# An attention pipeline with the value products four units behind the scores instead of two

## The edit

The area of the second weights gets room for two more homes for squares, so the first three attentions have six and the fourth keeps four. In those three the values follow the scores by four units, with two pairs of values left over behind the last scores instead of one; the fourth keeps its lag of two. Since the new homes lie in the area of the second weights, their load waits until the third attention's value products are done.

```diff
-        def squares(u):
-            return prob[:, u % 4, :, 0:unit_width(u)]
+        def squares(b, u):
+            home = u % homes(b)
+            area = prob[:, home, :, :] if home < 4 else spare[:, home - 4, :, :]
+            return area[:, :, 0:unit_width(u)]
...
+        spare = w2[:, at:at + 4 * N].rearrange("p (a h n) -> p a h n", a=2, h=2)
+        at += 4 * N
         assert at <= E * HC * D
+
+        def homes(b):
+            return 6 if b < B - 1 else 4
...
             sp.wait_ge(row_done, B)
             sp.wait_ge(conv_done, 2 * B)
+            sp.wait_ge(av_done, NU * (B - 1))
             sp.dma_start(w2[:], t["w2"]).then_inc(s_w2, 16)
...
-                    if n >= 4 or b > 0:
-                        act.wait_ge(av_done, NU * b + n - 3)
-                    nc.scalar.activation(squares(n), score_bank(b, n)[:, :, 0:unit_width(n)], ACT.Square,
+                    if n >= homes(b) or b > 0:
+                        act.wait_ge(av_done, NU * b + n - homes(b) + 1)
+                    nc.scalar.activation(squares(b, n), score_bank(b, n)[:, :, 0:unit_width(n)], ACT.Square,
                                          bias=ones[:, 0:1], scale=0.25).then_inc(sq_done, 1)
...
-                for n in range(0, NU + 2, 2):
+                lag = homes(b) - 2
+                for n in range(0, NU + lag, 2):
                     if n < NU:
                         scores(n)
                         scores(n + 1)
...
-                    if n == NU and b < B - 1:
+                    if n == NU + lag - 2 and b < B - 1:
                         pe.wait_ge(sq_done, NU * b + NU - 2)
                         pe.wait_ge(xn_ready, b + 2)
                         turned_chunks(ring[0], xn, xt_done)
-                    if n > 0:
-                        values(n - 2)
+                    if n >= lag:
+                        values(n - lag)
```

More of the change, by code:

```diff
@@ L586, in attend @@
                     if len(UNITS[n][1]) == 1:
-                        diag, heads = squares(n)[:, :, 0:P], [[0, PAIR]]
+                        diag, heads = squares(b, n)[:, :, 0:P], [[0, PAIR]]
                     else:
-                        diag = squares(n).rearrange("p h (k n) -> p h k n", n=P)[:, :, ::2, :]
+                        diag = squares(b, n).rearrange("p h (k n) -> p h k n", n=P)[:, :, ::2, :]
                         heads = [[0, PAIR], [0, 2]]
@@ L1510, in values @@
                                 last = nc.tensor.matmul(att[g % 2][QUAD * q:QUAD * q + QUAD, P * j:N],
-                                                        va[:, j, h, :], squares(u)[:, i, at:at + N - P * j],
+                                                        va[:, j, h, :], squares(b, u)[:, i, at:at + N - P * j],
                                                         start=(j == 0), stop=(j == 3))
                     last.then_inc(av_done, 2)
-                for n in range(0, NU + 2, 2):
+                lag = homes(b) - 2
+                for n in range(0, NU + lag, 2):
                     if n < NU:
```

## The program it belongs to

```python
h = _L0_tok_ref(x, ...)                       # conv, relu, pool, 2-D DFT, norm: 4 x 512 x 192
h = h + _L0_attn_ref(_layernorm(h), Wq, Wk, Wv, Wo)
h = h + _L0_ffn_ref(_layernorm(h), ...)       # 8 experts, top 1; scan over tokens

# inside the attention, phi(x) = [1, x/2, x (x) x / (4 sqrt 2)], so
# phi(q).phi(k) = 1 + s/4 + s*s/32 = ((s/4 + 1)^2 + 1) / 2   with s = q.k
kv = jnp.cumsum(k[..., None, :] * v[..., :, None], axis=2)      # causal
num = jnp.einsum('bhlD,bhldD->bhld', q, kv)
den = jnp.einsum('bhlD,bhlD->bhl', q, jnp.cumsum(k, axis=2)) + EPS
y = num / den[..., None]
```

## The kernel as it stood

| | before |
|---|---|
| median of 3 runs | 422.3 us (422.19 to 423.77) |
| profiled execution, time / span | 422.88 us / 421.1 us |
| TensorE (PE) busy | 365.9 us, 87% |
| VectorE (DVE) busy | 272.2 us, 65% |
| ScalarE (ACT) busy | 149.8 us, 36% |
| GpSimd (POOL) busy | 108.0 us, 26% |
| chain that ended last, by engine | PE 63%, DVE 17%, ACT 6%, issue 6% |
| last value products of attentions 1 to 3 begin | 95.89, 149.67, 201.63 us |
| first gather of expert rows in the chain | 262.32 us |

### Profiler output for the unedited kernel

The page is one execution under the profiler, slowest core; times in us unless marked ns, Lnnn a source line. Parts: engine busy times, 40 slices in busy tenths (PEclk is TensorE's granted clock), DMA queues, the critical chain, the costliest instruction groups (busy, mean ns, idle before and its releaser), DMA issues.

```text
span 421.1 us, 7868 instructions
## 1 busy us (share of the span) xinstructions
PE 365.9 (87%) x2752; PEld 258.3 (61%) x2753; DVE 272.2 (65%) x858; ACT 149.8 (36%) x299; POOL 108.0 (26%) x141
## 2 busy tenths in 40 slices
PE   7996799889898898978998998889799999998273
PEld 4482277336383364743675536788698999887251
DVE  5699995960387993896033388747456556665883
ACT  1001021773116832077433461454334433341000
POOL 1079000430004410043101243301544433431100
PEclk9999889999998999999996899989999999999555
DMA  8668303000000000095003002210421121113504
GB/s 273 191 187 305 101 0 100 2 4 2 0 2 0 2 2 1 2 382 168 2 0 90 0 2 76 80 34 9 154 64 51 47 54 46 44 53 55 170 3 149
DMA packets 21571, 30.58 MB, mean 73 GB/s; under 512 B 9876, under 2 KB 18132, under 8 KB 21028
## 3 DMA queue, kind: packets, MB, share of 16 engines
q1 hardware_dynamic: 17812, 24.02, 17.8%
q0 software_dynamic: 2208, 5.29, 4.3%
q10 hardware_dynamic: 1520, 0.86, 0.7%
HBM read 24.20 MB, written 5.96 MB: 72 GB/s over the span
## 4 chain that ended last, share of the span: by engine, by line
PE 63%; DVE 17%; ACT 6%; issue 6%; DMA 3%; POOL 3%; DVEq 1%; ACTq 0%; POOLq 0%
PE upper L1660 10%; PE ring L1494 6%; PE upper L1510 6%; PE ring L1646 6%; ACT probs L661 4%; PE ring L1401 4%; PE ring L1650 4%; POOL probs L591 3%; PE ring L1407 2%; PE upper L1566 2%; PE upper L1573 2%; PE ring L1382 1%; PE upper L1330 1%; PE ring L1461 1%; PE ring L1345 1%
## 5 line engine op out<-in xcount | busy, mean ns | idle before, releaser
L591 POOL TENSOR_SCALAR_AFFINE_SELECT probs<-probs 128x256 f32<-128x256 f32 (+1 forms) x72 | 41.2, 575 | 171.0 <-ACT probs L661 170.3
L661 ACT ACTIVATE probs<-ring,ones 128x768 f32<-128x768 f32 (+1 forms) x54 | 51.9, 993 | 24.2 <-PE ring L1494 16.9
L743 ACT ACTIVATE probs<-ring,qk 128x128 f32<-128x128 f32 x138 | 38.1, 377 | 55.3 <-PE ring L1650 33.1
L1660 PE MATMUL upper<-w,probs 128*128 x276 | 51.3, 337 | 2.6 <-DVE probs L1128 1.8
L1660 PEld LDWEIGHTS upper<-w,probs 128*128 128x128 f32 x276 | 45.5, 194 | 4.9 <-issue 4.6
L1494 PE MATMUL ring<-qk 32*128 32x512 f32 (+3 forms) x276 | 44.2, 534 | 3.1 <-ACT probs L661 3.1
L1510 PE MATMUL upper<-probs,va 128*32 128x512 f32 (+3 forms) x384 | 35.1, 461 | 11.8 <-POOL probs L591 11.8
L607 POOL DMA_INDIRECT ffn_by_token<-probs,target x23 | 23.0, 999 | 70.6 <-DVE probs L1136 63.5
L792 DVE SCALAR_TENSOR_TENSOR wide<-w,wdw,wide 128x1024 f32<-128x1024 f32 (+1 forms) x36 | 36.7, 1071 | 0.4
L1494 PEld LDWEIGHTS ring<-qk 32*128 32x128 f32 x276 | 20.4, 198 | 25.4 <-ACT probs L661 20.7
L1646 PE MATMUL ring<-xsT,qk 128*128 128x128 f32 x276 | 35.5, 279 | 0.6 <-DVE qk L1115 0.6
(11 more groups left out here) (337 smaller groups left out, 643.8 us busy)
## 6 DMA issues: line engine op xcount, KB each, us to landing
w<-in_w SPq DMA_DIRECT2D x1, 4608.0 KB, 14.7
w1a<-in_w1a SPq DMA_DIRECT2D x1, 3072.0 KB, 10.2
w<-in_x SPq DMA_DIRECT2D x4, 512.0 KB, 3.8
w<-in_x SPq DMA_DIRECT2D x8, 256.0 KB, 5.0
w1b<-in_w1b SPq DMA_DIRECT2D x1, 1536.0 KB, 14.6
tokens<-x_all SPq DMA_DIRECT2D x4, 384.0 KB, 8.7
x_all<-ffn_by_token SPq DMA_DIRECT2D x4, 384.0 KB, 5.2
wide<-scores_linear SPq DMA_DIRECT2D x1, 1024.0 KB, 5.1
```

The lines of the kernel that those rows point to most:

```text
L591: nc.gpsimd.affine_select(diag, diag, heads + [[1, P]], ALU.is_ge, minus_one, base=0, channel_multiplier=-1).then_inc(p_ready, 1)
L661: nc.scalar.activation(squares(n), score_bank(b, n)[:, :, 0:unit_width(n)], ACT.Square, bias=ones[:, 0:1], scale=0.25).then_inc(sq_done, 1)
L743: nc.scalar.activation(hT[slot][:, c, :], ring[slot][:, c % 2, P * (c // 2):P * (c // 2) + P], ACT.Gelu_apprx_tanh, bias=b1_col[slot][:, c ...
L1660: last = nc.tensor.matmul(att[2][:, 0:D], hT[slot][:, c, :], w2[:, bass.ds((e * HC + c) * D, D)], start=(c == 0), stop=(c == HC - 1))
```

## On the chip

New time over old: 0.987, so faster.

| | before | after |
|---|---|---|
| median, 20 executions each | 423.4 us (421.61 to 426.48) | 420.66 us (413.56 to 423.99) |
| ratio, 95% interval | | 0.987 (0.984 to 0.990) |
| profiled execution, time / span | 422.88 / 421.1 us | 420.64 / 418.8 us |
| TensorE (PE) busy | 365.9 us | 370.8 us |
| chain that ended last | PE 63%, DVE 17% | PE 66%, DVE 22% |

The kernel became faster, but by less than was forecast: 413.3 us was predicted with a range of 410.0 to 417.5, and the median is 420.66 us. Of the 7.4 us between the two, 1.1 us lie in the base, since the forecast took its 9 us off a median of three (422.3 us). The ratio leaves out executions over 1.5% above the fastest of their kernel, which are 12 of the 20 of the changed kernel and none of the kernel before, so it makes the gain look larger than it is: all 20 against all 20 give 2.7 us in the medians.

The account below looks back on a forecast made before the run. It took TensorE, though with idle gaps, as the engine in shortest supply in the three attentions. Some 3 us each, 9 us in all on the path, came off a 422.3 us median, giving 413.3 us, range 410.0 to 417.5.

Parts of the forecast that it names:

- the waits for the masks: Third attention: TensorE's 3.2 us idle ahead of the value products, ending with GpSimd's masking, goes with a lag of four units.
- the second weights cost nothing: Load of the second weights: takes 14.7 us and lands some 45 us ahead of the first gather, so nothing is lost.
- what an attention gives: Each of the first three attentions: 2.0 to 2.5 us by idle time alone, some 3 us with shorter score pairs.
- new waits for squares: Slower filling at an attention's start: scores of units 3 to 5 wait for squares of 0 to 2, about 1.2 us.
- the last term: Score pairs stretched by ScalarE's pace in each of the three attentions shorten too, up to 1 us each.
- the forecast's first two terms: Per attention: 3.2 us of waits for masks go, about 1.2 us of new waits for squares come.
- a score taking less than half a square: Filling of an attention: squares take 1.0 and 0.9 us, a score somewhat less than half of that; basis of the 1.2 us.
- all three gains lie on the path: Behind the first three attentions: some 3 us each, 9 us in all, count in full since TensorE's projection follows at once.
- its strongest way to end slower: TensorE's clock drops in the three attentions, adding 12 us against a gain of 9, giving 425 us; chance of slower 0.04.

## Looking back

### Why the prediction was wrong, and what of it was right

**Right: the waits for the masks go, and the second weights cost nothing.** In the first attention, TensorE's 3.1 us of waits for GpSimd's masks are gone, and the only wait left is 0.6 us for the first squares. The load of the second weights lands at about 213.5 us, some 60 us ahead of its first use.

**Mis-sized: what an attention gives.** The forecast took 3.2 us of waits for the masks off, put 1.2 us of new waits for squares on, and took off up to 1 us more because scores paced by ScalarE would shorten: some 3 us for each attention. From the prefix sums at the start of the first attention to those of the second, both at full clock, the time went from 51.86 to 49.82 us: 2.04 us. TensorE's idle time in it fell from 5.45 to 2.41 us, by the 3.1 us of the masks; no new wait for squares shows (0.57 us before, 0.58 us after). But its busy time rose from 46.41 to 47.41 us, where the last term had it fall. The score pairs of 384 columns did not shorten: in the second group of heads the time from their start to that of the value products behind them went from 0.86 to 1.33 us, since with the values no longer in the way the second score of a pair now stands until the square that frees its bank is done (its weight load ends a wait of 0.19 us for ScalarE). So the last term had the wrong sign, and that 2.04 us is close to the forecast's first two terms is luck, as the 1.2 us did not come as waits and about 1 us came as busy time. The 1.2 us also rested on a score taking less than half a square, read off a row that gives the mean of one product; the eight products of two scores took 1.14 us and their two squares 2.12 us, so a score takes a little over half.

**Wrong, and the main cause: that all three gains lie on the path.** The gain fell short for three reasons of like size, 2.0 us by the sizes above, 2.3 us here and 2.2 us by the clock; this one is the largest by a little and the best shown. The forecast said that TensorE's projection follows an attention at once, so that all of a gain lies on the path. The projection does follow, but the turning (transposition) of the attended rows behind it needs VectorE's eviction of the last group of heads, and beside the second attention VectorE's program has the whole convolution of the fourth sequence ahead of that eviction: 13.1 us from 139.47 us on. Before the change that eviction was done 0.35 us before TensorE came; after it, TensorE waits 2.48 us. With four of the convolution's seven taps left out, the span times its mean granted clock falls by 2.3 us (from 387.8 to 385.5 us) with the lag of four, and by nothing (393.2 and 393.3 us) with the lag of two. With the lag of four in the second attention alone the kernel takes 423.05 us against 423.4 us, a ratio of 0.999 (0.996 to 1.002). So of the three attentions only the first and the third gave their part. The second had 2.9 us to give: from its prefix sums to the next stage behind the turning, the kernels without those taps take 37.89 us with a lag of two and 34.96 us with a lag of four, both at full clock. With the eviction moved in behind the convolution's second tap and nothing left out, the same stretch is some 2 us shorter than in the changed kernel when its length is multiplied by its clock (35.1 against 37.2 us), and the mean time of the kernel is 418.2 us against 420.4 us.

**Wrong in the account, though named as a danger: the clock.** The forecast had the clock only in its strongest way to end slower, 12 us with a chance of 0.04, and none of it in the sum. Over 20 executions the clock withholds 30.8 us (span less span times clock) against 28.6 us before: 2.2 us of the missing gain. Part of it seems to lie in the new wait: in both profiles that have a wait of 2.5 us there, the changed kernel's and that of the lag of four in the second attention alone, the clock falls to half within it, and the turning takes 2.84 us where it took 1.47 us before. With a filler of zero products there the withheld part is 28.5 ± 1.0 us, but the mean time is only 1.6 ± 1.2 us lower. And the kernels without the four taps, which have no such wait, still had 31.3 ± 0.8 us withheld, so another part lies elsewhere and is not settled. What the eight profiles of this study show is that a fall begins some 5 to 6 us into an attention in 12 of 16 attentions with a lag of four (3.4 us long, three times 6.8 us), and in 4 of 8 with a lag of two (3.4 us long). About the start of the fourth attention the falls last 10.2 us in the three profiles with a lag of two in the first and third attention; with a lag of four they last 13.7 us in three of five and 10.2 us in the other two. Together that would be enough for 2 us, but the numbers are small and no run took it apart. A fall also costs more than it did: 1.58 us from the first attention to the second with a lag of four, 0.98 us with a lag of two, for 3.4 us at half clock.

The sum: 2.0 us from the first attention and about as much from the third (from its prefix sums to those of the fourth 44.76 us before, at a clock of 0.99, and 42.36 us with the eviction moved, at 1.00), 2.9 us from the second, some 7 us, where 9 were forecast; 2.3 us of that stay behind VectorE's convolution, 2.2 us are taken by the clock. That leaves 2.5 us, and 3.2 ± 0.6 us were measured between the mean times.

### What to carry to other kernels

When a stretch of one engine is shortened, look at every other engine's program over the same stretch and read how far ahead each one stands where the first next needs it. Here VectorE was ahead by 0.35 us and the gain to be made was 2.9 us, so most of it was bound to turn into a wait; the order of work on the engine that was not the bottleneck decided it. Where executions differ by several microseconds, compare span times granted clock beside the time, and ask for the two separately.

### What the runs showed of the hardware

The granted clock makes up most of what differs between executions of one kernel: over 20 executions the span went from 411.8 to 422.2 us, and span times clock stayed between 385.5 and 389.5 us. A fall to half clock costs about half its length where TensorE has little idle time. In the kernel with a lag of four and without the four taps, the stretch from the second attention to the pointwise stage took 36.61 us with a fall of 3.4 us in it and 34.96 us without one: 1.65 us. The Trainium skill ("TensorE: Matmul & The Clock Gate", Terms) gives the penalty as the throttled time times one less the share of pulses that pass; these rows agree. Where TensorE waits for others a fall costs less: from the prefix sums of the first attention to those of the second, a lag of two took 51.86 us without a fall and 52.84 us with one of 3.4 us, 0.98 us more, and a lag of four 49.82 and 51.40 us, 1.58 us more.

The Trainium skill ("TensorE: Matmul & The Clock Gate", Part 1) also says that "the default state is throttled, and activity releases the throttle". The wait of 2.48 us with a fall in it, and the filler that took that fall away in the one profile, agree with it. The attentions do not bear it out: TensorE, busy for 22.73 of 23.40 us there instead of 19.6 to 19.7 us, was not granted more clock but rather less, with a fall in 12 of 16 attentions against 4 of 8, and so few do not settle it.
